# A recommender forward pass on one core: TensorE's stages reordered, the words of two tiles prepared together, prologue and tail rearranged

**Profiler page.** How to read it: one execution, slowest core, us unless ns; L and a number is a source line. 1 busy time by engine, 2 the same in 40 slices (tenths; PEclk the granted TensorE clock), 3 DMA queues, 4 the chain that set the end, 5 groups by cost and what they waited for, 6 DMA issues and landing times.

```text
span 482.9 us, 13888 instructions
## 1 busy us (share of the span) xinstructions
PE 422.4 (87%) x5590; PEld 363.7 (75%) x5590; DVE 401.8 (83%) x755; ACT 193.9 (40%) x420; POOL 342.5 (71%) x363
## 2 busy tenths in 40 slices
PE   0305948999999999999999999999999999999997
PEld 0104837888888798888878888887888888788876
DVE  6469889799897979989797998979799897979651
ACT  0742755415253441525344152534415253441533
POOL 5777777777777777777777777777777777777500
PEclk9999998999999999999999999999999999999999
DMA  5964251111111111111111111011011111010000
GB/s 177 368 204 128 62 158 17 16 30 17 31 16 32 15 13 30 14 29 14 30 13 14 30 13 30 13 30 14 13 30 14 29 14 25 13 14 14 13 3 1
DMA packets 26504, 21.04 MB, mean 44 GB/s; under 512 B 12993, under 2 KB 25329, under 8 KB 26353
## 3 DMA queue, kind: packets, MB, share of 16 engines
q1 hardware_dynamic: 14768, 14.60, 9.8%
q0 software_dynamic: 11488, 6.09, 9.5%
q10 hardware_dynamic: 224, 0.03, 0.0%
HBM read 20.66 MB, written 0.02 MB: 43 GB/s over the span
## 4 chain that ended last, share of the span: by engine, by line
PE 74%; DVE 10%; ACT 9%; issue 4%; DMA 2%; SPq 1%; ACTq 0%; DVEq 0%
PE pt L800 19%; PE pf L753 16%; PE pf L754 15%; PE pt L732 10%; PE pt L810 5%; ACT weight L876 4%; PE pw L720 4%; PE pt L792 3%; DVE picked L551 2%; DVE own_rest L512 2%; PE pt L739 1%; PE pw L773 1%; DMA vb_sb<-in_video_b 1%; ACT title_sums L884 1%; ACT own_high L892 1%
## 5 line engine op out<-in xcount | busy, mean ns | idle before, releaser
L388 POOL DMA_INDIRECT rows<-in_table,fslot x359 | 342.3, 953 | 113.2 <-issue 108.2
L753 PE MATMUL pf<-own_high,q_hot 128*128 128x462 f32 x399 | 155.4, 389 | 4.0 <-DVE picked L551 4.0
L754 PE MATMUL pf<-own_rest,q_hot 128*128 128x462 f32 x399 | 148.6, 373 | 0.0
L876 ACT ACTIVATE weight<-pw 128x784 f32<-128x784 f32 x128 | 102.2, 868 | 27.7 <-PE pw L720 26.8
L800 PEld LDWEIGHTS pt<-xt,w_sb 128*128 128x128 f32 x840 | 94.9, 192 | 5.8 <-ACT xt L917 5.8
L800 PE MATMUL pt<-xt,w_sb 128*128 128x128 f32 x840 | 97.8, 277 | 0.9 <-ACT xt L917 0.5
L753 PEld LDWEIGHTS pf<-own_high,q_hot 128*128 128x128 f32 x399 | 75.0, 188 | 16.5 <-DVE picked L551 7.2
L754 PEld LDWEIGHTS pf<-own_rest,q_hot 128*128 128x128 f32 x399 | 75.3, 189 | 7.2
L502 DVE TENSOR_TENSOR lo_hot<-lo,beside 128x2048 bf16<-128x2048 bf16 x64 | 77.6, 1212 | 0.0
L551 DVE SCALAR_TENSOR_TENSOR picked<-cand_of,ocand,pf 128x462 f32<-128x462 f32 x57 | 39.3, 690 | 43.2 <-PE pf L754 43.1
L720 PEld LDWEIGHTS pw<-hi_part,lo_hot 60*128 60x128 bf16 x2048 | 32.3, 94 | 44.7 <-DVE hi_part L505 19.7
(11 more groups left out here) (108 smaller groups left out, 280.7 us busy)
## 6 DMA issues: line engine op xcount, KB each, us to landing
rows<-in_table,fslot POOLq DMA_INDIRECT x359, 2.4
piece<-in_own_table SPq DMA_DIRECT2D x10, 231.0 KB, 4.1
q_row<-q_rows SPq DMA_DIRECT2D x15, 128.0 KB, 3.1
xt<-in_own_table SPq DMA_DIRECT2D x7, 231.0 KB, 3.8
w_sb<-in_w SPq DMA_DIRECT2D x1, 1536.0 KB, 9.7
h<-in_own_table SPq DMA_DIRECT2D x6, 231.0 KB, 4.2
weight<-in_video_t SPq DMA_DIRECT2D x1, 1024.0 KB
scaled<-in_own_table SPq DMA_DIRECT2D x4, 231.0 KB
```

The lines of the kernel that those rows point to most:

```text
L388: pool.indirect_dma_start(out=rows[s][:, f, :], out_offset=None, in_=table, in_offset=bass.IndirectOffsetOnAxis(ap=fslot[s][:, f:f + 1], a ...
L753: nc.tensor.matmul(pcand, hot[:, j, :], own_high[k][:, j, :], start=(j == 0), stop=False)
L754: last = nc.tensor.matmul(pcand, hot[:, j, :], own_rest[k][:, j, :], start=False, stop=(j == JS - 1))
L876: nc.scalar.activation(weight[:, :, first_item:first_item + n * GI].rearrange("p h (n i) -> p i h n", i=GI), pw[:, 2 * half:2 * half + 2, ...
```

**Starting point.**

| | us |
|---|---|
| time, median of 3 runs | 485.27 (485.11 to 486.13) |
| profiled execution, its own time | 484.76 |
| profiled execution, span | 482.9 |
| TensorE busy | 422.4 (87%) |
| VectorE busy | 401.8 (83%) |
| GpSimd busy | 342.5 (71%) |
| ScalarE busy | 193.9 (40%) |
| title matmuls of three tiles in a row start, by the chain of waits | 244.29, 272.34, 300.58 |
| TensorE's idle before `candidates` (L753), ended by VectorE's pick | 4.0, 14 times, longest 0.4 |

**Task.**

```python
def reference(...):
    idx = Xi[:, :, 0]                                    # B=2048, F=26, V=12500, E=32
    fm_first_order = first_tables[f_idx, idx] * Xv
    emb = second_tables[f_idx, idx] * Xv[:, :, None]
    sum_emb = jnp.sum(emb, axis=1)
    fm_second_order = 0.5 * (sum_emb * sum_emb - jnp.sum(emb * emb, axis=1))
    title_emb = jnp.sum(title_table[title_feature] * title_value[:, :, None], axis=1)   # L=20 words, VT=6250 rows
    video_emb = video_feature @ video_W.T + video_b
    deep_emb = jnp.concatenate([emb.reshape(B, F * E), title_emb, video_emb], axis=1)
    x = jax.nn.relu(deep_emb @ W1 + b1)                  # 896 to 512
    x = jax.nn.relu(x @ W2 + b2)                         # 512 to 256
    return (jnp.sum(fm_first_order, axis=1) + jnp.sum(fm_second_order, axis=1)
            + jnp.sum(x, axis=1) + bias[0])
```

**Change tried.** The fold of tile t's title sums moves from the end of one tile body to behind the first products of the next. The title's 49 matmuls are issued in two halves, with field 3's candidates between them; the second layer stands ahead of field 2's candidates. The first layer waits for its input in two steps. ScalarE's copies of the weight matrix are issued by halves, one of them between the two copies of the transposed input, and `second_sum` stands ahead of the title's copies. The index arithmetic on the words (`words`, `spread_words`) is done once for two tiles, on operands twice as wide. In the prologue the splitting of the pieces, the one-hots and the gathers' indices stand in another order, and the late pieces are split in groups of 5, 5 and 4 instead of 7 and 7; in the last tile one share's transposes stand earlier.

```diff
@@ -72,10 +72,12 @@
 EARLY_SLOTS, LATE_SLOTS = 8, 5
 SLOT_OF = [n % EARLY_SLOTS if n < EARLY else (n - EARLY) % LATE_SLOTS for n in range(len(PIECES))]
 USES = [SLOT_OF[:n + 1].count(SLOT_OF[n]) for n in range(len(PIECES))]
-A_STAGES = [range(0, 3), range(3, JS)]
+A_STAGES = [range(0, 4), range(4, JS)]
 RING = 2
 
-AHEAD = 2
+
+WORDS = 2 * GROUPS
+TITLE_STAGES = [range(0, HI // 2), range(HI // 2, HI)]
...
@@ -347,10 +348,10 @@
             sp.dma_start(b2_sb[:], b2.to_broadcast([P, H2])).then_inc(weights_loaded, 16)
             sp.dma_start(bias_sb[:], bias.to_broadcast([P, 1])).then_inc(weights_loaded, 16)
 
-            def reload_words(t, s):
-
-                sp.wait_ge(word_step, 5 * (t - 2) + 2)
-                load_words(t, s)
+            def reload_words(p):
+
+                sp.wait_ge(word_step, 5 * (p - 1) + 2)
+                load_words(p)
...
@@ -361,20 +362,18 @@
             sp.wait_ge(q_written, 16)
             load_q(1, 1)
             load_q(2, 0)
-            reload_words(2, 0)
+            reload_words(1)
             for n in range(EARLY, len(PIECES)):
                 load_piece(n)
-                if n == EARLY + LATE_SLOTS - 1:
-                    reload_words(3, 1)
             for t in range(2):
                 reload_q(t + 3, 1 - t)
-                reload_words(t + 4, t)
+            reload_words(2)
...
@@ -449,48 +448,55 @@
                 nc.vector.tensor_copy(fslot[s][:], findex[:, t, :]).then_inc(index_ready, 1)
                 nc.vector.tensor_copy(ocand[s][:], own_c[:, t, :]).then_inc(cand_moved, 1)
 
-            def words(t, s, loads):
-
-                dve.wait_ge(words_loaded[s], 32 * loads)
-                index, value = tindex[s][:], tvalue[s][:]
+            def words(p):
+
+                dve.wait_ge(words_loaded, 32 * (p + 1))
+                index = tindex[:].rearrange("q t g -> q (t g)")
+                value = tvalue[:].rearrange("q t g -> q (t g)")
...
-                dve.wait_ge(word_step, 5 * t + 4)
-
-                if not isinstance(t, int) or t > 0:
-                    dve.wait_ge(hots_ready, t * CHUNKS)
+
+            def spread_words(p):
+
+                def twice(a):
+                    return a.unsqueeze(2).to_broadcast([Q, WORDS, 2])
+
+                dve.wait_ge(word_step, 5 * p + 4)
+
+                if not isinstance(p, int) or p > 0:
+
+                    dve.wait_ge(hots_ready, 2 * p * CHUNKS)
                 nc.vector.tensor_copy(key2[:], twice(whi[:]))
                 nc.vector.tensor_copy(lo2[:], twice(wlo[:]))
                 nc.vector.tensor_copy(part2[:], twice(wrest[1][:])).then_inc(word_step, 1)
...
-            def one_hots(t, chunks):
+            def one_hots(p, half, chunks):
+                t = 2 * p + half
 
                 def against(n):
                     return counting_p[0:Q, 0:n].unsqueeze(1).to_broadcast([Q, GC, n]).rearrange("q g (n x) -> q g n x", x=2)
 
                 def pairs(a, c, n):
-                    return a[0:Q, c * GC:(c + 1) * GC, :].unsqueeze(2).to_broadcast([Q, GC, n // 2, 2])
+                    g = half * GROUPS + c * GC
+                    return a[0:Q, g:g + GC, :].unsqueeze(2).to_broadcast([Q, GC, n // 2, 2])
...
@@ -616,29 +622,29 @@
             dve.wait_ge(counting_ready, 1)
             nc.vector.tensor_copy(counting_pairs[0:Q, :], counting[:].bitcast(fp32)).then_inc(counting_ready, 1)
             dve.wait_ge(counting_ready, 2)
-            words(0, 0, 1)
-            one_hots(0, [0, 1])
-            for n in range(0, 5):
-                subtract_high(n)
+            words(0)
+            spread_words(0)
+            one_hots(0, 0, [0, 1])
             dve.wait_ge(index_loaded, 16)
             other_slots()
             own_rows()
             prepare(1, 1)
-            for n in range(5, 9):
+            one_hots(0, 0, [2])
+            for n in range(0, 2):
                 subtract_high(n)
-            one_hots(0, [2])
-            for n in range(9, EARLY):
+            one_hots(0, 0, [3])
+            for n in range(2, JS):
                 subtract_high(n)
-            one_hots(0, [3])
-            words(1, 1, 1)
-            one_hots(1, [0])
             dve.wait_ge(own_constants_loaded, 32)
             nc.vector.tensor_copy(q_of_p, q_of[:]).then_inc(constants_moved, 1)
             dve.wait_ge(constants_moved, 1)
             dve.wait_ge(q_loaded[1], 16)
             own_one_hots(1, 1, 0)
-            one_hots(1, [1])
+            one_hots(0, 1, [0])
+            for n in range(JS, EARLY):
+                subtract_high(n)
             own_one_hots(1, 1, 1)
+            one_hots(0, 1, [1])
             dve.wait_ge(values_loaded, 16)
             nc.vector.tensor_copy(fvalue_p, fvalue[:, 0, :]).then_inc(value_moved, 1)
 
@@ -646,29 +652,34 @@
                 t = 2 * u + s
                 splitting = isinstance(t, int) and t == 0
 
+                def split(a, b):
+                    if splitting:
+                        for n in range(EARLY + a, EARLY + b):
+                            subtract_high(n)
+
                 fields(u, s, prepared=True)
-                one_hots(t + 1, [2])
+                one_hots(u + s, 1 - s, [2])
                 look_up(t + 1, 1 - s, 0)
-                if splitting:
-                    for n in range(EARLY, EARLY + JS):
-                        subtract_high(n)
-                else:
+                split(0, LATE_SLOTS)
+                if not splitting:
                     own_one_hots(t + 1, 1 - s, 2)
-                one_hots(t + 1, [3])
-                words(t + 2, s, u + 2)
+                if s == 0:
+                    words(u + 1)
+                one_hots(u + s, 1 - s, [3])
+                split(LATE_SLOTS, 2 * LATE_SLOTS)
+                if s == 0:
+                    spread_words(u + 1)
                 look_up(t + 1, 1 - s, 1)
-                if splitting:
-                    for n in range(EARLY + JS, len(PIECES)):
-                        subtract_high(n)
-                else:
+                if not splitting:
                     own_one_hots(t + 1, 1 - s, 3)
-                one_hots(t + 2, [0])
+                second_bias(t, ph2, h2_summed, t + 1)
+                one_hots(u + 1, s, [0])
+                split(2 * LATE_SLOTS, 2 * JS)
                 if not splitting:
                     look_up(t + 1, 1 - s, 2)
-                second_bias(t, ph2, h2_summed, t + 1)
                 dve.wait_ge(q_loaded[s], 16 * (u + 1 + s))
                 own_one_hots(t + 2, s, 0)
-                one_hots(t + 2, [1])
+                one_hots(u + 1, s, [1])
                 if not splitting:
                     look_up(t + 1, 1 - s, 3)
                 own_one_hots(t + 2, s, 1)
...
@@ -723,15 +734,16 @@
                         last.then_inc(half_summed, 1)
                 last.then_inc(hots_used, 1)
 
-            def title(t):
-
-
-                pe.wait_ge(weight_copied, (t * CHUNKS + CHUNKS) * (BANKS // 2) + BANKS // 2)
-                for h in range(HI):
+            def title(t, blocks):
+
+                if blocks[0] == 0:
+                    pe.wait_ge(weight_copied, (t * CHUNKS + CHUNKS) * (BANKS // 2) + BANKS // 2)
+                for h in blocks:
                     g = h % FPB
                     last = nc.tensor.matmul(ptitle[g * E:(g + 1) * E, :], ttable[:, h, :],
                                             weight[:, h, :], start=(h < FPB), stop=(h >= HI - FPB))
-                last.then_inc(title_summed, 1)
+                if blocks[-1] == HI - 1:
+                    last.then_inc(title_summed, 1)
 
             def fold_title(t):
 
@@ -781,6 +793,7 @@
                 before_last = isinstance(t, int) and t == TILES - 2
                 own = own_of(t + 1)[0:OWN - 1] if before_last else own_of(t + 1)
                 products(t + 1, 0)
+                fold_title(t)
                 candidates(t + 1, 0, A_STAGES[0])
                 products(t + 1, 1)
 
@@ -794,31 +807,31 @@
                         last.then_inc(transposed, 1)
                 candidates(t + 1, 0, A_STAGES[1])
 
-                pe.wait_ge(xt_ready, 2 * t + 2)
                 for m in range(KH):
                     for k in range(KB):
+                        if m == 0 and k in (0, FPB):
+                            pe.wait_ge(xt_ready, 2 * t + (1 if k == 0 else 2))
                         last = nc.tensor.matmul(ph1[:, m, :], w1_sb[:, k, m * P:(m + 1) * P], xt[s][:, k, :],
                                                 start=(k == 0), stop=(k == KB - 1))
                 last.then_inc(h1_summed, 1)
                 products(t + 1, 2)
                 candidates(t + 1, 1, range(JS))
                 products(t + 1, 3)
-                if 2 in own:
-                    candidates(t + 1, 2, range(JS))
                 pe.wait_ge(h1_ready, t + 1)
                 for k in range(KH):
                     last = nc.tensor.matmul(ph2, h1[s][:, k, :], w2_sb[:, k, :], start=(k == 0), stop=(k == KH - 1))
```

(131 more changed lines are left out.)

**Estimate beforehand.** GpSimd's gathers were taken to cap some 20 us of gain (TensorE 12.6, start 6 to 9): span no earlier than about 466, plus 2 of hand-overs, plus 2 from span to run time: 470.0 us, range 467.5 to 475.5.

**After the run.** New time over old: 0.9668, so faster.

| | before | after |
|---|---|---|
| time, median, us | 485.39 (485.11 to 486.13, 4 runs) | 469.64 (468.37 to 469.96, 4 runs) |
| ratio, 95% interval | | 0.9668 [0.9647, 0.969] |
| profiled execution, its own time, us | 484.76 | 469.38 |
| profiled execution, span, us | 482.9 | 467.6 |
| second scaling starts, us | 79.11 | 74.01 |

The span fell by 15.3 us: 5.1 by the second scaling, 8.5 over the 13 tiles behind it (365.90 became 357.44), 1.7 from the 15th scaling to the end (37.9 became 36.15).

What follows compares the result with a forecast made beforehand.

Steps and rivals of the forecast that it cites:

- GpSimd's stream would bind: GpSimd's gathers, unchanged by the change, take 27.4 us for a tile's 22 and keep the span from ending before about 466.
- The fold of the title sums moved behind the next products: TensorE at each tile's end: placing the fold later hides about 0.8 of 0.96 us idle.
- The rest of the reordering: TensorE between candidate stages: second layer and half the title matmuls fill waits for the pick, 0.3 us a tile.
- ScalarE's extra copy: ScalarE, one more weight copy before the second xt copy: expected to cost 0.2 us.
- The start 6 to 9 us earlier at the second scaling: VectorE's repacked start: fewer subtracts in front and filled idle waits bring the second scaling 6 to 9 us earlier.
- The last gather landing at 458.3 us: End of GpSimd's stream: last gather ends at 455.90 as before, and landing takes 2.4 us more.
- hand-overs: End of the run: some 2 us on top of the earliest span end, making 468.
- the floor: Earliest span end, about 466: last gather landed at 458.3, about 2 us for its share, 5.6 after the last activation.

**Why the prediction came out right, and which of its steps did not.**

The total, 470.0 us forecast and 469.64 measured, was right for the reason given in the main: GpSimd's gathers cap the gain. That it came within 0.4 us is luck, as several terms missed and largely cancelled. The main cause of the measured time is that the reordering made TensorE faster than GpSimd can gather. TensorE's own pace fell from 28.15 to 27.04 us a tile (measured with one gather left out of each tile from the third on; with all gathers but the order of the start as before it was 27.03 to 27.17), 1.1 us a tile, while the 22 gathers of a tile need 27.5. So only 0.65 us a tile arrived in the time. The chain of work that ended last follows GpSimd's gathers up to the 15th of the 16 tiles: their share, with the gaps between them, went from nothing to 91%. One gather less a tile took 5.7 us off the kernel after (469.64 to 463.94) and nothing off the kernel before (485.66 against 485.20).

Point by point:

- That GpSimd's stream would bind, and that a tile's gathers need 27.4 us and hardly waited: right. In the profile before this engine was 71% busy and in no part of the chain. But of its 113 us idle 108 were issue, 0.30 between each two gathers, which no run made shorter. Busy plus issue made 27.4 of 28.15 us.
- The fold of the title sums moved behind the next products, at 0.8 us a tile: too large. Moved alone in the kernel before it brought 8.1 us (485.36 to 477.27), 0.58 a tile. Of the 0.96 us between title and products 0.41 are the fold's own matmuls, which TensorE has to do wherever they stand; its two idle times there, 0.37 and 0.18, make 0.55, which is about what came back. TensorE's waits for VectorE's pick ahead of the candidates stayed (2.2 us in 8 times from 161 to 385 us, as before).
- The rest of the reordering (second layer ahead of the candidates, title in halves, first layer in two steps) at 0.3 us, with 0.2 off for ScalarE's extra copy: too small. It is the remaining 0.5 of the 1.1, and TensorE, in the trace with 21 gathers a tile, was busy for all of the 224.0 us from 161 to 385, with no wait on ScalarE. The two misses cancelled in part: 0.9 was forecast for TensorE alone, 1.1 measured. How the 0.5 splits among those three, the words prepared for two tiles at once and the rest was not tried.
- The start 6 to 9 us earlier at the second scaling: too much, it was 5.1. VectorE stood idle for 7.8 us, until the q rows (the input of the look-ups on chip) had landed at 33.8 us, and the second scaling waited 1.35 us for its gathers.
- The last gather landing at 458.3 us, as the change leaves the stream alone: about 1.6 too early, by two errors. The 2.4 us to landing were added to the gather's end, but they run from its start: the kernel after scaled the last of the last tile's four shares of fields at 459.90, 2.36 after its last gather started. So the row gave about 457.4. And the stream ended 2.6 us later than before, its last gather starting at 457.54 and not at 454.95. GpSimd was busy with its 359 gathers for 345.1 us in place of 342.3, and one gather in the start, which took 3.29 us and not 0.94, makes most of this.
- Some 2 us of hand-overs on top of the floor: not there. From the last share's scaling at 459.90 to the last hidden-layer activation at 461.92 passed 2.0 us, as estimated, and 5.7 from there to the end, 467.6. That floor was forecast at 466, and the hand-overs made it 468. The path was another one as well: what ended the run was the gathers of the tile before the last, its scaling at 431.45 and TensorE's 36.15 us from there. The last gather's share was ready some 0.45 us before TensorE came to it (scaled by 460.19, transposed from 460.64). The late gather and the missing hand-overs cancelled too.

The parts don't add up to the whole, because the gathers cap it. The fold moved alone brought 8.1 us; taken back alone from the full change it cost 1.9 (469.64 to 471.56). The start put back alone cost nothing: the kernel then took 468.29 us, and TensorE held 86% of the chain. The start's worth of 5.4 us appears only where the gathers are out of the way (469.32 against 463.94, both with 21 gathers a tile).

**What to carry to other kernels.**

Before costing a change on the engine that sets the pace, add busy and issue time of each other engine that loops by the tile: here 27.4 us against a tile of 28.15 left room for 0.7, and what goes beyond it shows only as far as that stream has a lead. A stream that never waits also turns the order of merit round: one gather fewer a tile was worth nothing before the change and 5.7 us after it. And a total that comes out right should be taken apart all the same: five sizes missed here, and four of them cancelled in pairs, more or less.

**What the runs showed of the hardware.**

An indirect gather occupied GpSimd for 0.94 to 0.95 us with 0.30 us between two in the steady tiles (single ones for up to 1.06), and its rows landed 2.3 to 2.4 us after its start in the median, 3.8 at the most. The Trainium skill, page "DMA: Bandwidth & Descriptors", section "Anatomy of one DMA — SWDGE (gpsimd) path", puts the fixed part of such a DMA at about 2.0 us; the medians agree to within 0.4.

The longer gathers stand nearly all in the start: many of those under a row of VectorE's fp32 subtractions with both inputs in SBUF took 1.1 to 1.4 us in place of 0.94. VectorE's timeline at the longest one, 23.41 to 26.70 us, in the kernel after:

```profile
23.05 0.62 DVE L518 TENSOR_TENSOR own_rest<-xt,own_high 128x462 fp32r<-128x462 f32 x1
23.60 0.62 DVE L518 TENSOR_TENSOR own_rest<-h,own_high 128x462 fp32r<-128x462 f32 x1
24.15 0.62 DVE L518 TENSOR_TENSOR own_rest<-scaled,own_high 128x462 fp32r<-128x462 f32 x1
24.70 0.62 DVE L518 TENSOR_TENSOR own_rest<-xt,own_high 128x462 fp32r<-128x462 f32 x1
25.25 0.62 DVE L518 TENSOR_TENSOR own_rest<-h,own_high 128x462 fp32r<-128x462 f32 x1
```

It ends 0.83 us after the last subtraction. The Trainium skill, page "SBUF — State Buffer", section "Who interferes with whom", says that a VectorE instruction with two SBUF inputs contends with a GpSimd instruction that reads SBUF, and infers that the generation of descriptors is spared by `tensor_tensor`. The lengthened gathers would speak against that inference, but they only coincide with the subtractions. In the same trace the gather at 66.22 us, also under subtractions, took 0.95, the one at 431.31 under the scaling, which is fp32 with both inputs in SBUF too, took 0.94, and a row of seven subtractions from 36.87 us left its gathers at 1.34 to 1.35. From 20 to 28 us the DMA engines were also 91% busy with the loads of the start. What made this one gather 3.29 us long was not separated and stays open.

TensorE's granted clock was 0.50 of full speed, the lower of its two levels (1.2 GHz), from 20 to 28 us in the kernel after, where the engine was busy for 2.06 us; it had been busy for 5.10 of the 20 us before. With one gather less a tile and the same start it was 1.00 from 20 to 28, with the same 2.06 us busy, after 5.51 of 20. The second scaling started at 74.01 and 73.69, so the start hung little on the clock. The two kernels with the old order of the start say the same: 0.50 with 22 gathers and 1.00 with 21, and the second scaling at 77.09 and 77.46.
